# A two-layer gated FFN with routed experts: the third batch's down products behind the experts, routing by batch, and a new order of all engines

**Profiler page.** The page is one execution under the profiler, slowest core; times in us unless marked ns, Lnnn a source line. Parts: engine busy times, 40 slices in busy tenths (PEclk is TensorE's granted clock), DMA queues, the critical chain, the costliest instruction groups (busy, mean ns, idle before and its releaser), DMA issues.

```text
span 166.6 us, 2521 instructions
## 1 busy us (share of the span) xinstructions
PE 148.2 (89%) x790; PEld 130.5 (78%) x790; DVE 129.0 (77%) x290; ACT 82.5 (50%) x189; POOL 102.8 (62%) x109
## 2 busy tenths in 40 slices
PE   0297999999999999985999999999999939989991
PEld 0276888988898898863999999999988628879890
DVE  0899999979995987934777997899769746398634
ACT  3799970784182064103568563964652110436750
POOL 5385667797389877798157739619535777750330
PEclk9999999999999999999999999999999995999999
DMA  4899999998002022239702162022222343331211
GB/s 103 264 331 366 387 405 339 234 212 318 28 31 98 31 94 93 84 93 344 256 0 81 39 201 79 2 91 67 79 77 84 94 110 109 95 95 64 67 63 63
DMA packets 14844, 23.63 MB, mean 142 GB/s; under 512 B 1974, under 2 KB 10375, under 8 KB 14704
## 3 DMA queue, kind: packets, MB, share of 16 engines
q1 hardware_dynamic: 13152, 19.48, 36.9%
q0 software_dynamic: 1536, 3.99, 7.5%
q10 hardware_dynamic: 144, 0.00, 0.0%
HBM read 15.29 MB, written 8.39 MB: 142 GB/s over the span
## 4 chain that ended last, share of the span: by engine, by line
PE 71%; DVE 11%; DMA 5%; issue 5%; POOL 3%; ACT 2%; DVEq 0%; POOLq 0%; ACTq 0%
PE hb L1057 30%; PE dn L1057 23%; PE tp L1057 5%; PE hb L1074 3%; PE tp L1178 3%; DMA wu_s<-wu 2%; PE dn L1074 2%; POOL buf L512 2%; DMA buf<-slots_in 2%; PE tp L1096 2%; DMA slots_in<-htok,put_at 1%; PE dk L1057 1%; DVE nf L777 1%; DVE xt L994 1%; DVE rden L859 1%
## 5 line engine op out<-in xcount | busy, mean ns | idle before, releaser
L1057 PE MATMUL hb<-xc,sup_s 128*128 128x256 f32 x136 | 30.8, 381 | 0.0
L1057 PEld LDWEIGHTS hb<-xc,sup_s 128*128 128x128 f32 x136 | 25.4, 190 | 3.2
L619 ACT ACTIVATE gate_a<-hb 128x256 f32<-128x256 f32 (+3 forms) x38 | 15.1, 401 | 18.8 <-PE hb L1057 18.1
L1057 PE MATMUL hb<-bufT,mup_w 128*112 128x320 f32 (+1 forms) x144 | 23.6, 317 | 0.7 <-issue 0.7
L1057 PE MATMUL dn<-sdn_s,hid 128*128 128x256 f32 x96 | 23.3, 401 | 0.1
L1057 PEld LDWEIGHTS hb<-bufT,mup_w 128*112 128x112 f32 (+1 forms) x144 | 21.5, 179 | 1.3 <-issue 0.9
L1057 PE MATMUL dn<-mdn_s,hidm 112*128 112x256 f32 x96 | 22.1, 380 | 0.0
L1057 PEld LDWEIGHTS dn<-sdn_s,hid 128*128 128x128 f32 x96 | 19.1, 200 | 3.3 <-DVE hid L887 0.5
L1057 PEld LDWEIGHTS dn<-mdn_s,hidm 112*128 112x128 f32 x96 | 17.7, 190 | 2.4 <-issue 0.3
L422 POOL DMA_INDIRECT slots_in<-htok,put_at x16 | 15.9, 991 | 4.6 <-issue 4.3
L573 ACT ACTIVATE gd<-df,gain 128x255 f32<-128x255 f32 x16 | 8.1, 507 | 20.0 <-DVE df L770 19.5
(11 more groups left out here) (146 smaller groups left out, 300.3 us busy)
## 6 DMA issues: line engine op xcount, KB each, us to landing
mup_s<-mup SPq DMA_DIRECT2D x4, 704.0 KB, 14.9
slots_in<-outb SPq DMA_DIRECT2D x10, 256.0 KB, 10.1
slots_out<-outb SPq DMA_DIRECT2D x8, 256.0 KB, 2.1
buf<-slots_in SPq DMA_DIRECT2D x4, 384.0 KB, 4.5
k<-k_cm SPq DMA_DIRECT2D x4, 256.0 KB, 4.3
xc<-x_cm SPq DMA_DIRECT2D x4, 256.0 KB, 7.0
sup_s<-sup SPq DMA_DIRECT2D x2, 512.0 KB, 7.6
xt<-x_tm SPq DMA_DIRECT2D x1, 1024.0 KB, 10.4
```

The source lines that it names most:

```text
L619: nc.scalar.activation(dst, src, ACT.Silu).then_inc(silu_ready, 1)
L1057: return nc.tensor.matmul(dst, w, m, start=first, stop=last)
```

**Old kernel.**

| | before |
|---|---|
| median of 3 runs | 167.96 us |
| profiled execution, its time and its span | 168.36 us, 166.6 us |
| TensorE busy | 148.2 us (89%) |
| VectorE busy | 129.0 us (77%) |
| GpSimd busy | 102.8 us (62%) |
| ScalarE busy | 82.5 us (50%) |
| TensorE waits for VectorE's first scans | 7.2 us |
| TensorE waits for VectorE's combine | 3.2 us in 2 waits, the longest 3.0 |
| TensorE waits for the loaded rows of the experts | 1.8 us in 2 waits |

**Task.**

```python
# B=4 batches, T=256 tokens, C=256 channels; E=8 experts, top 2, capacity 320 rows each
def bi_wkv(r, k, v, w, u, time_emb):       # two linear scans over the tokens, one each way
    ek, ekv = exp(min(k, 30)), exp(min(k, 30)) * v
    nf, df = scan(a*decay + ekv), scan(b*decay + ek)      # forward, and nb, db in reverse
    base = sigmoid(r) * (nf + nb - ekv + euk*v) / max(df + db - ek + euk, 1e-8)
    return base * (0.8 + 0.2*tf)

def ffn0(x):                               # x flattened to (1024, 256)
    top, sel = top_k(x @ router, 2); cw = softmax(top)
    # each token's row goes to slot pos of expert sel; rows beyond 320 are dropped
    h = silu(gate) * up                    # 8 experts, 256 -> 2*176 -> 256
    routed = sum(cw * out_buf[sel, pos])
    shared = (silu(x @ g) * (x @ u)) @ down       # 256 -> 2*704 -> 256
    return routed + shared

def ffn1(x):
    rw = softmax(top_k(x @ W_gate.T, 2))
    return relu(x @ W_up.T) @ W_down.T + sum(rw) * (x @ W_expert)

x = x + ffn0(bi_wkv(x, fside, fside, w0, u0, cond))
x = x + ffn1(bi_wkv(x, fside, fside, w1, u1, cond))
```

**Patch.** The down products of batch 2 move from the stretch before the experts to the one behind them; two more shared chunks (of batch 3) move the other way, so 22 stand ahead and 2 behind. The routing runs in four rounds of a batch each instead of three, the scatters are spread otherwise between GpSimd's products, the fills of unused rows (`pads`) come before GpSimd's first product, 15 of the 19 idle products behind the first chunks go (one `FILL` entry of 4 is left), and the tables that place the scan steps, the products of the rows and the shares of VectorE and GpSimd are new.

```diff
--- before.py
+++ after.py
@@ -25,35 +25,34 @@
 SLOTS = E * CAP
 SLOT_TILES = (CAP + P - 1) // P
 EXP30 = 10686474581524.463
-ROUNDS = ((0, 2), (2, 3), (3, 4))
+ROUNDS = ((0, 1), (1, 2), (2, 3), (3, 4))
 NCHUNK = JC + 1
 L1W = CH * (3 * C + E)
 L1X = CH * (2 * C + E)
-SPLIT = 2
+SPLIT = 4
 EARLY_AT = 1
 EARLY = 7
-FILL = {2: 5, 3: 7, 6: 7}
+FILL = {5: 4}
 AHEAD = 5
-HIGH_AT = (3, 10)
-HOLD = (1, 6)
-SILU_FIRST = (0, 1, 2, 3, 5, 7, 8, 13, 14, 16, 17, 18)
-
-TURN_AT = (6, 11, 15)
-ROUTE_AT = (6, 11, 15)
-RANK_AT = (7, 13, 16)
-PLACE_AT = (8, 12, 15)
-LOW_AT = (7, 8)
-FETCH_AT = 35
+HIGH_AT = (6, 10)
+HOLD = (1, 5)
+SILU_FIRST = (0, 6, 9, 12, 14, 15, 17, 19, 21, 22)
+
+TURN_AT = (9, 13, 17)
+ROUTE_AT = (0, 10, 13, 17)
+RANK_AT = (6, 11, 14, 17)
+PLACE_AT = (6, 10, 14, 17)
+LOW_AT = (5, 8)
+FETCH_AT = 37
 STEPS = 6
-STEPS0 = (6, 1, 2, 0, 0, 0, 0, 0, 2, 4, 1, 0, 2, 0, 0, 0, 0, 0, 0)
-STEPS1 = (0, 0, 0, 0, 0, 0, 0, 0, 0, 0, 0, 0, 0, 1, 0, 1, 0, 0, 0, 2, 1, 0, 0, 0, 3, 2, 0, 2, 0, 3, 0, 1, 1, 0, 2, 0, 3, 1, 0, 1, 0, 0, 0, 0)
-DOWN_BEHIND = (10, 14, 19)
-TAKE_BEHIND = (15, 16, 19)
-GATE_AT = (6, 7)
-SPREAD = {5: 0, 8: 0, 10: 2, 11: 8, 13: 8, 14: 8, 15: 8}
-H0_ON_VECTOR = (0, 3)
-Q1_ON_VECTOR = (2, 3)
-PADS_AT = (5, 5, 5, 5, 5, 5)
+STEPS0 = (4, 1, 0, 1, 3, 0, 1, 0, 2, 0, 0, 4, 1, 0, 1, 0, 0, 0, 0, 0, 0, 0, 0, 0)
+STEPS1 = (0, 0, 0, 0, 0, 0, 0, 0, 0, 0, 0, 0, 0, 0, 0, 1, 0, 0, 0, 2, 1, 0, 1, 0, 1, 3, 1, 1, 1, 0, 3, 1, 1, 1, 1, 2, 0, 0, 3, 0, 0, 0, 0, 0)
+DOWN_BEHIND = (12, 18)
+TAKE_BEHIND = (13, 18)
+GATE_AT = (5, 9)
+SPREAD = {8: 1, 9: 2, 13: 6, 15: 8}
+H0_ON_VECTOR = (3,)
+Q1_ON_VECTOR = (1, 3)
 
 def adaln_ffn(nc, x_cm, x_tm, k_cm, cond, wu, router, sup, sdn, mup, mdn, l1w, out):
     slots_in = nc.dram_tensor("slots_in", (SLOTS, C), F32).ap()
@@ -438,12 +437,6 @@
 
             pads = (hid[JR:P, :, JC], sdn_s[JR:P, JC], hidm[IB:IA, :, 1], mdn_s[IB:IA, :, 1], hidm[0:IB, :, 1, CAP:], hidm[:, :, 0, CAP:])
 
-            def pads_behind(step):
-                for i, pad in enumerate(pads):
-                    if PADS_AT[i] == step:
-                        nc.gpsimd.memset(pad, 0.0).then_inc(padded, 1)
-                        pool.wait_ge(padded, i + 1)
-
             def low_mup(e):
                 pool.wait_ge(mup_high, e + 1)
                 nc.gpsimd.tensor_tensor(mup_w[:, e % 2, 1], mup_s[:, e], mup_w[:, e % 2, 0].bitcast(F32), ALU.subtract).then_inc(mup_low, 1)
@@ -453,6 +446,10 @@
                     if at == step:
                         low_mup(e)
 
+            pool.wait_ge(consts, 7 + E)
+            for i, pad in enumerate(pads):
+                nc.gpsimd.memset(pad, 0.0).then_inc(padded, 1)
+                pool.wait_ge(padded, i + 1)
             values(0)
             bonus(0, 0)
             for c in range(CH):
@@ -477,7 +474,6 @@
                     scatter_behind(4 * b + 3)
                     pool.wait_ge(euv_ready, b + 2)
                     pool.wait_ge(ekv_ready, b + 3)
-                    pads_behind(4 * b + 1)
             scatter_behind(4 * B - 1)
             lows_behind(2 * B)
             def behind_steps(c):
@@ -1007,6 +1003,8 @@
                                                    op0=ALU.add, op1=ALU.mult).then_inc(h1_gated, 1)
 
             halves()
+            for b in range(len(DOWN_BEHIND), B - 1):
+                take_shared(b)
             combine(0)
             gate_x1(0)
             combine(1)
@@ -1101,6 +1099,8 @@
                 _, b, j = chunks[u]
                 if b == 0 and j % 2 == 0:
                     pe.wait_ge(ld_sup[j // 2], 16)
+                if b >= 1 and j == 0:
+                    pe.wait_ge(h0_ready[b], 1)
                 if chunk_before(u):
                     pe.wait_ge(hid_ready, chunk_before(u))
                 bank_ = ub[chunk_banks[u][0]]
@@ -1120,7 +1120,7 @@
                 pe.wait_ge(hid_ready, last_chunk)
                 if b >= 2:
                     pe.wait_ge(sh_taken, b - 1)
-                if b == B - 1:
+                if b == len(DOWN_BEHIND):
                     pe.wait_ge(mo_taken, 2 * E)
                 for i in tiles:
                     for j in range(NCHUNK):
@@ -1197,7 +1197,7 @@
 
             def expert_down(e):
                 if e == 0:
-                    pe.wait_ge(sh_taken, B - 1)
+                    pe.wait_ge(sh_taken, len(DOWN_BEHIND))
                     pe.wait_ge(ld_mdn, 32)
                 pe.wait_ge(hid_ready, nearly + 2 * e + 2)
                 for r in range(SLOT_TILES):
@@ -1226,6 +1226,8 @@
 
             for u in range(nlate, nchunks):
                 shared_up(u)
+            for b in range(len(DOWN_BEHIND), B - 1):
+                shared_down(b)
             shared_down(B - 1, range(TB - 1))
```

**Forecast.** Up to the experts, VectorE and GpSimd were taken to bound the kernel. Gains of 1.4 + 0.6 + 1.0 = 3.0 us led from 167.96 to about 165.0 us, 8 times in 10 between 162.4 and 168.2.

**Effect.** Change in run time: +1.6%.

The changed kernel takes 170.87 us (median of 10 runs, 170.17 to 171.63), beside 170.38 us for the kernel before in the same series; the ratio is 1.0161, with a 95% interval of 1.0118 to 1.0203. By the ratio it is 1.6% slower, where 165.0 us had been forecast. The ratio compares the fast executions of each kernel alone; over all executions the two medians lie only 0.5 us apart, since those of the kernel before spread from 167.29 to 172.16 us. In a second series the medians are 170.54 and 169.20 us, the ratio 1.0105 (1.0053 to 1.0158).

What follows compares the result with a forecast made beforehand.

Steps and rivals of the forecast that it cites:

- The experts would start 1.4 us earlier: Before the experts: TensorE, held by last-batch routing and two more chunks, comes free near 74 us; experts start 1.4 us earlier.
- The scatters would end near 69 us: GpSimd before the experts: last gating product ends near 53.5 instead of 56.08; twelve scatters take 15 us, ending near 69.
- The fills moved to the front: At the start: moved fills delay GpSimd's first product by 1 us, counted only in the slower case.
- the sentence on the slower side: TensorE stands some 5 us early, its clock falls, fills delay GpSimd 1 us; experts start 2 us later, total 169.5 us.
- The first gather 0.6 us earlier: Behind the experts: the first gather, formerly behind a numerator, can start about 0.6 us earlier than 127.93.
- A shorter wait spares the clock, 1.0 us: Half down product behind the first combine's wait takes about 2.7 instead of 4.44 us; 1.0 us of that counted.
- The added 1.7 us of work: TensorE behind the experts: 5.2 us of down product added, 3.5 of up products removed; net fits the 2.96 us wait.
- The experts themselves as they are: In the expert stage: the expert products stay unchanged.

**Why the prediction was wrong.**

**The outcome and its main cause.** The forecast was 165.0 us, from three gains of 1.4, 0.6 and 1.0 us. The kernel takes 170.87 us, a ratio of 1.0161 (1.0118 to 1.0203) to the kernel before where 0.982 was forecast. Part of the distance in us is in the base: the forecast counted from 167.96, the median of three executions, and over ten the kernel before took 170.38. The main cause of the loss is none of the things that the change is about. In the new order, with 36 product instructions fewer ahead of the experts, a 16 KB packet of TensorE's own code is fetched in the middle of the last expert's store (126.75 us; 122.4 before, when nothing hung on it). The store's last packets then trickle in, it lands 3.33 us after its issue (3.5 to 3.9 in three other traces with this order behind the experts) instead of at most 2.04 before, and the gather, the combine and the whole second layer stand behind it. Holding TensorE back until the store had landed moved the packet behind it and brought the store to 1.96 us. Putting 24 idle products far ahead, which moved it in front, brought it to 1.96 us too, and the kernel to 167.69 us from 170.54, about the time of the kernel before (ratio 1.0044, 1.0001 to 1.0086). That is still not the 165.0 of the forecast: the experts' earlier start and the earlier gather failed by themselves.

**The experts would start 1.4 us earlier.** This is the step of the sum that failed first: they start 0.55 us later. The forecast had the rows loaded early enough and TensorE free near 74 us, where before it was free at 74.2 and then waited for the rows until 75.52. It came free at 76.4. Behind the turning of the last batch's rows (their transposes and routing products) TensorE does the same work in both kernels, 36 instructions of up products and 24 of a down product (chunks 17 to 21 and the second batch's down now, chunks 15 to 19 and the third's before), about 13 us. So its end hangs on when those rows are turned, 60.77 us now, 59.87 before, and on a wait behind it that is new, 1.30 us for the last ranks. What was taken out ahead of the turning, 15 idle products and a down product, about 12 us, came back as waits (4.26 us at the second batch, 0.76 and 0.32), as two more chunks (3.5 us), and as a chunk at half clock (3.78 us instead of about 2). I had foreseen that most of the idle products would turn into waiting, but not that the rest would come back too, nor the wait for the ranks.

**The scatters would end near 69 us.** 70.9: the gating product came 1.6 us earlier, of the 2.6 that I gave it, and the scatters then waited 1.18 us for the third batch's places, which VectorE wrote at 60.20 us, 58.94 before. That batch had a routing round of its own before as well, so it isn't the finer rounds that show here but VectorE coming to it later. It cost little by itself, as TensorE was the later one: it waited 0.16 us for the second part of the rows.

**The fills moved to the front.** I had put them only into the sentence on the slower side, at 1 us. With three of the six, the long one among them, taken away from the front the first expert product came 0.8 us earlier in the trace. The kernel took 169.76 us instead of 170.54, but the ratios to the kernel before (1.0161 and 1.0105, the intervals overlap) don't show that gain. A term of this size belonged in the sum. The larger loss that I then read out of the first profile, 1.7 us because VectorE's small operation stood behind a GpSimd fill, is real in that execution and came again in smaller size: the operation took 1.85 us when it began at 4.93 us and 0.31 when it began at 4.61, and then a like one took 1.31 us from 5.46, behind the same fill, where it takes 0.16 with the fill moved away. The Trainium skill (SBUF — State Buffer, "SBUF: two separate sides") says that GpSimd and VectorE take a shared pair of ports by an exclusive lock for a whole instruction, and VectorE only for some kinds of operation. The traces agree with both: the three held operations ended 0.02 to 0.04 us behind a fill, the long one (6.75 us) or the one before it (4.88 us), and three others of VectorE, at 4.95, 5.17 and 5.37 us, ran beside the long fill in 0.17 to 0.18 us each. Whether the held ones are of the kind that the page means, no trace shows.

**The first gather 0.6 us earlier.** The numerator (a sum on GpSimd) that stood ahead of it was indeed gone, but the numerator and the landing of the store had come at the same moment before (127.03 and by 127.07 us), so nothing was to be had there. Without the collision (in the run with 24 idle products ahead) the time from the beginning of the last expert's first copy to the gather is 4.44 us, against 4.50 before: 0.06 us and not 0.6. With it, 5.82.

**A shorter wait spares the clock, 1.0 us.** The mechanism was right and the size too small. With 1.48 us of wait for the first combine the half down product behind it takes 2.75 us, with 2.77, 2.94 or 2.96 us of wait in three traces it takes 4.44, a difference of 1.7. The length of the wait alone doesn't settle it: the kernel before with all fills in front waited 2.94 us too and kept the clock,

```profile
138.98 0.74 PE L1235 MATMUL tp<-ident,xt 128*128 128x128 f32 x4 [2.94 <-DVE xt L996]
139.56 2.76 PE L1054 MATMUL dn<-sdn_s,hid 128*128 128x256 f32 x12
```

In the changed kernel the late store used up what the added work had taken from the wait (2.77 against 2.96), so nothing of it came. The added 1.7 us of work did fit into the wait, as forecast.

**The experts themselves as they are.** They take 0.47 us longer from the first product to the last copy. Of it 0.3 is a gap before the second group of products (1.10 instead of 0.79 us from the transposes), and 0.16 is the fourth group of up products (3.14 instead of 2.98 us); why was not looked into.

**What stays open.** The kernel before spreads over 5 us (166.2 to 171.2 in 25 executions, at a granted clock of 1.0 at the short end and 0.97 at the long one), and I have one trace of it, of 168.36 us. What the longer ones lose is open. Against them the changed kernel loses little or nothing, and the account above is against the traced one. And the code packet doesn't move as simply as a count of instructions: with 9 more idle products at the second batch it stayed in the store's burst (126.9 us), with 10 more at the very start it was gone from it (123.3 us), and 24 moved it no further than 10. Which instruction asks for the packet was not found.

**What to carry to other kernels.**

When work is taken off an engine, ask what stands behind the last dependence that the engine meets before the next stage; if that part is the same size as before, the rest returns as waits, and a wait of some 3 us can cost clock besides. Look in the DMA view for packets of program code near every transfer that something waits for: an edit that changes the length of TensorE's program can move them, and one inside such a transfer cost 1.4 us here, 2.9 with the clock behind it. So an order of engines is compared fairly only with the code packets looked at; here a few idle products at a harmless place were worth more than the reordering. And before a forecast is counted from the median of three executions, look how far they spread (167.29 to 172.16 us here).

**What the hardware showed that was not expected.**

- With a code packet of 0.02 MB inside the burst of a 320 KB store, the store's last packets (22 in three traces, 11 in a fourth) went by themselves and ended 1.3 to 1.8 us behind the burst, and the store landed in 3.3 to 3.9 us instead of 1.96 (three traces). In all four they start within 0.02 us of the end of the code packet.
- A GpSimd fill of 1.80 us held a VectorE operation on 4 elements a lane for 1.85 us in one execution. In another of the same program that operation ran ahead of the fill, and a later one of the same size was held for 1.31 us, while three between them ran beside the fill in 0.18 us or less.
- The same wait of TensorE cost 0 us in the product behind it when it was 1.48 us long and 1.7 us when it was 2.77 to 2.96 us long, except in one trace, where a wait of 2.94 us cost nothing.
